# A decoder layer with routed experts: x and its gate matrices as 16-bit halves, and five shared-expert pairs among the last pipeline steps

### What is the reference?

```python
Bu_proj = (x @ B_w.T) @ C_w.T                       # 256 -> 64 -> 256
h = exclusive_scan(sigmoid(log_decay), Bu_proj)     # along the 128 rows
x = layernorm(x + sigmoid(x @ gate_w.T + gate_b) * h)

Sim = x@w1 + (ctx@w2).T + (x*w3) @ ctx.T + b_sim    # per sequence, 128 x 128
hq  = softmax(Sim, axis=2) @ ctx
hc  = softmax(max(Sim, axis=2), axis=1) @ x
x = layernorm(x + concat([x, hq, x*hq, x*hc]) @ W_qv + b_qv)

shared = (silu(x @ sw1) * (x @ sw3)) @ sw2          # 256 -> 512 -> 256
logits = x @ router_w.T + experts_bias              # 8 experts, the best 2 are taken
moe = sum over the 2 of softmax weight * expert(x)  # each like the shared one
x = layernorm(x + shared + moe)
```

### What was edited?

Four things change. x transposed and the two matrices of x, times 2^8, are split into 16-bit high and low halves, and the two products of x take three 16-bit matmuls each where one f32 matmul stood. ScalarE makes the high half of x, GpSimd the low half, one pair ahead. The shared expert's first pairs, now five, begin in the last three steps of the pipeline, in TensorE's order ahead of or between that step's own work; their loads no longer wait behind the padding. One pair less is left for the tail, and the rows that the tail takes as extras are spread over four places in place of three. Buffers and PSUM banks are moved to make room (x has two buffers, not three).

```diff
-FILL = 4
+FILL = 5
-        g_ps, u_ps = bank(1, 2), bank(3, 2)
+        g_ps, u_ps = bank(1, 2), bank(4, 2)
-        x_sb = a.ring(3, W2)
+        x_sb = a.ring(2, W2)
+        xT16 = a.take(W2).bitcast(F16).rearrange("p (a n) -> p a n", a=2)
-        gm = a.take(DC * 512).rearrange("p (c n) -> p c n", c=DC)
+        gm = a.take(DC * 512).bitcast(F16).rearrange("p (a c n) -> p a c n", a=2, c=DC)
-        EXTRA = (6, 12, 18)
+        EXTRA = (5, 10, 15, 20)
...
 @block.sync, for i in STEPS
+                if i == NP:
+                    sp.wait_ge(addx_s, NP)
+                    for q in range(3):
+                        load_first(q)
...
-            for q in range(3):
-                load_cx(q)
+            for q in range(3, FILL):
+                load_first(q)
             sp.wait_ge(cnti_s, 1)
...
-            load_cx(3)
             sp.wait_ge(table_s, 1)
...
 @block.gpsimd, for i in range(-1, NP + 6), behind scatter(e, 1)
+                if real(i + 1):
+                    pool.wait_ge(xThi_s, i + 2)
+                    g.tensor_tensor(xT16[:, 1, :], xT_sb[(i + 1) % 2], xT16[:, 0, :], ALU.subtract).then_inc(xTlo_s, 1)
                 if real(c):
                     norm_pool(pool, mv2, mv2_s, nrm2, ve2_s, rs2_s, mr2_s, nb2_s, x2_s, c)
...
 @block.scalar
+            s_.activation(gm[:, 0, :, 0:D], gw_raw, ACT.Copy, scale=WSCALE).then_inc(gm_s, 1)
...
+                if i in (NP + 1, NP + 2):
+                    c_tanh(i - NP - 1)
+                    c_hi(i - NP - 1)
+                if i == NP + 3:
+                    c_y(0)
+                    c_tanh(2)
...
+                if real(i + 1):
+                    act.wait_ge(xT_in[(i + 1) % 2], 16 * turn(i + 1, 2) + 16)
+                    wait(act, gate_mm, i + 1)
+                    s_.copy(xT16[:, 0, :], xT_sb[(i + 1) % 2]).then_inc(xThi_s, 1)
...
 @block.vector
+                if i == NP + 1:
+                    c_stt1(0)
+                    c_stt2(0)
+                if i == NP + 2:
+                    c_lo(0)
+                    c_stt1(1)
+                    c_stt2(1)
+                if i == NP + 3:
+                    c_lo(1)
+                    c_stt1(2)
...
 @block.tensor, for i in STEPS
+                if i == NP + 1:
+                    pe.wait_ge(wlo_s, UNITS)
+                    pe.wait_ge(th_s, NP)
+                    c_g(0)
+                    pe.wait_ge(hqT_s, NP)
+                    pe.wait_ge(hc_s, NP)
+                    c_u(0)
+                if i == NP + 2:
+                    c_up(1)
+                if i == NP + 3:
+                    c_g(2)
...
-                    pe.wait_ge(xT_in[a % 2], 16 * turn(a, 2) + 16)
+                    pe.wait_ge(xTlo_s, a + 1)
...
-                            last = mm(bp_ps[:, s, :], part(xT_sb[a % 2], ch, s), gm[:, ch, D:2 * D], start=ch == 0, stop=ch == DC - 1)
+                            for k, (pa, pw) in enumerate(PARTS):
+                                last = mm(bp_ps[:, s, :], part(xT16[:, pa, :], ch, s), gm[:, pw, ch, D:2 * D],
+                                          start=ch == 0 and k == 0, stop=ch == DC - 1 and k == 2)
...
-                            last = mm(gate_ps[:, s, :], part(xT_sb[a % 2], ch, s), gm[:, ch, 0:D],
-                                      start=a == 0 and ch == 0, stop=a > 0 and s == 1 and ch == DC - 1)
+                            for k, (pa, pw) in enumerate(PARTS):
+                                last = mm(gate_ps[:, s, :], part(xT16[:, pa, :], ch, s), gm[:, pw, ch, 0:D],
+                                          start=a == 0 and ch == 0 and k == 0, stop=a > 0 and s == 1 and ch == DC - 1 and k == 2)
...
+                if i == NP + 2:
+                    c_down(0)
+                if i == NP + 3:
+                    c_u(2)
...
-            for q in range(FILL + 1):
-                if q < FILL:
-                    c_up(q)
-                if q >= 1:
-                    c_down(q - 1)
+            c_down(1)
+            for q in range(3, FILL):
+                c_up(q)
+                if q == 3:
+                    pe.wait_ge(place_s, NP // 2)
+                    pe.wait_ge(count_s, NP // 2)
+                c_down(q - 1)
+            c_down(FILL - 1)
 
             pe.wait_ge(table_s, 1)
```

More of the change, by code:

```diff
@@ L88, in bank @@
             return ps[:, i * 512:(i + n) * 512]
-        x1T_ps = bank(0)
-        x2T_ps = bank(1).bitcast(F16)
+        x1T_ps = bank(1)
+        x2T_ps = bank(0).bitcast(F16)
         gate_ps = bank(2).rearrange("p (s n) -> p s n", s=2)
@@ L104, in build, with cy_ps @@
         apow_ps, gm_ps = bank(6)[:, 0:D], [bank(7)[:, 0:D], bank(5)[:, 0:D]]
-        g_ps, u_ps = bank(1, 2), bank(3, 2)
-        ty_ps = bank(5, 2).rearrange("p (h n) -> p h n", h=2)[:, :, 0:D]
-        cy_ps = [bank(7), bank(5)]
+        g_ps, u_ps = bank(1, 2), bank(4, 2)
+        ty_ps = bank(6, 2).rearrange("p (h n) -> p h n", h=2)[:, :, 0:D]
+        def cy_ps(q):
+            return bank(6) if q == 0 else bank((3, 0)[q % 2])
         wall = sb("wall", [P, UNITS, 2, H], F16)
@@ L122, in build @@
         ones_b = sb("ones_b", [P, P], BF16)
+        scales_b = sb("scales_b", [3, P], BF16)
         iota8 = sb("iota8", [P, E])
@@ L176, in build @@
         dest = sb("dest", [P, TU, 2], U32)
-        AREA = 22750
+        AREA = 22686
         area = sb("area", [P, AREA])
         a = Arena(area, 0, AREA)
-        x_sb = a.ring(3, W2)
-        c_sb = a.ring(4, W2)
+        x_sb = a.ring(2, W2)
+        xT16 = a.take(W2).bitcast(F16).rearrange("p (a n) -> p a n", a=2)
         xT_sb = a.ring(2, W2)
-        cT_sb = a.ring(2, W2)
         th = a.take(W2)
         bpw = a.take(W2)
-        gm = a.take(DC * 512).rearrange("p (c n) -> p c n", c=DC)
+        gm = a.take(DC * 512).bitcast(F16).rearrange("p (a c n) -> p a c n", a=2, c=DC)
         apow = a.take(D)
         x1pre = a.take(W2)
+        c_sb = a.ring(4, W2)
+        cT_sb = a.ring(2, W2)
         qT = a.take(W2)
@@ L212, in build @@
         bias_part = [wx[0:1, 0, k, :].bitcast(BF16) for k in range(2)] + [wx[0:1, 1, 0, :].bitcast(BF16)]
+        gw_raw = x2T[0].bitcast(F32).rearrange("p (c n) -> p c n", c=DC)
         Bw_sb = x1[0][0:S, 0:D]
@@ L221, in build @@
         ysh = f.ring(FILL, W2)
-        tge = f.take(NT * E).rearrange("p (j e) -> p j e", e=E)
-        tmask = f.take(E * E).rearrange("p (a b) -> p a b", b=E)
         r = Arena(area, f.at, AREA)
@@ L228, in build @@
         tthg = r.take(2 * H)
+        tge = tthg[:, 0:NT * E].rearrange("p (j e) -> p j e", e=E)
+        tmask = tthg[:, NT * E:NT * E + E * E].rearrange("p (a b) -> p a b", b=E)
         th32 = r.take(2 * H)
@@ L239, in build @@
         k1_in, k2_in = sems("k1_in k2_in")
-        x_in = [sem(f"x_in{i}") for i in range(3)]
+        x_in = [sem(f"x_in{i}") for i in range(2)]
         c_in = [sem(f"c_in{i}") for i in range(4)]
@@ L254, in build @@
         out_done = [sem(f"out_done{i}") for i in range(2)]
-        pool_k, exp_s, rw_s, bias_in_s, part_s, rest_s, dk_s, set_mm, apow_s, gm_s, wplus_s, pad_s = sems(
-            "pool_k exp_s rw_s bias_in_s part_s rest_s dk_s set_mm apow_s gm_s wplus_s pad_s")
+        pool_k, exp_s, gmlo_s, xThi_s, xTlo_s, rw_s, bias_in_s, part_s, rest_s, dk_s, set_mm, apow_s, gm_s, wplus_s, pad_s = sems(
+            "pool_k exp_s gmlo_s xThi_s xTlo_s rw_s bias_in_s part_s rest_s dk_s set_mm apow_s gm_s wplus_s pad_s")
         whi_s, wlo_s = sems("whi_s wlo_s")
@@ L283, in build @@
         K1 = [(decay[:, 0, :], log_decay), (bias_in[:, 0:D], gate_b), (bias_in[:, D:2 * D], b_qv), (ident[:, :], c_ident),
-              (Bw_sb, Bw), (CwT_sb, CwT), (gm[:, :, 0:D], gwT.rearrange("(c p) n -> p c n", p=P))]
+              (Bw_sb, Bw), (CwT_sb, CwT), (gw_raw, gwT.rearrange("(c p) n -> p c n", p=P))]
         K2 = [(tri[:, :], c_tri), (wsim_sb[:, :, :], w_sim), (bsim_sb[:, :], b_sim.partition_broadcast(P)),
@@ L349, in load_x @@
             def load_x(p):
-                load(x_sb[p % 3], x, p).then_inc(x_in[p % 3], 16)
+                load(x_sb[p % 2], x, p).then_inc(x_in[p % 2], 16)
             def load_c(p):
@@ L374, in _, with load_cx, load_first @@
             load_c(1)
-            load_x(2)
             load_c(2)
+            def load_cx(q):
+                wait(sp, cu_mm, q - 2)
+                sp.dma_start(cxT[q % 3], x2Td[q]).then_inc(cx_in[q % 3], 16)
+            def load_first(q):
+                sp.wait_ge(x2T_out[q % 2], 16 * turn(q, 2) + 16)
+                load_cx(q)
             for i in STEPS:
                 c, d = i - 2, i - 4
+                if i == NP:
+                    sp.wait_ge(addx_s, NP)
+                    for q in range(3):
+                        load_first(q)
                 if SPARE <= i < SPARE + E:
@@ L384, in _ @@
                 if real(i) and real(i + 2):
-                    sp.wait_ge(gate_mm, i + 1)
+                    sp.wait_ge(xTlo_s, i + 1)
                     load_xT(i + 2)
@@ L392, in _ @@
```

(163 more changed lines are left out.)

### What does the profiler show before the change?

One profiled execution on the slowest core, in us unless ns is written; L12 is line 12 of the kernel. 1 busy time (PEld: TensorE's weight loads), 2 busy tenths in 40 slices (PEclk: granted clock), 3 DMA queues, 4 the chain that ended last, 5 costly groups with the idle time before them and its releaser, 6 DMA issues.

```text
span 1404.8 us, 32775 instructions
## 1 busy us (share of the span) xinstructions
PE 1326.8 (94%) x10495; PEld 1121.4 (80%) x10496; DVE 884.3 (63%) x2231; ACT 617.9 (44%) x1108; POOL 563.7 (40%) x827
## 2 busy tenths in 40 slices
PE   4999999999999977799999999999999998999995
PEld 2688888888888866588888888888888887888874
DVE  3678888888887655345545445454454547777786
ACT  2566656656666533233333333333333334444443
POOL 1235666666666645022232232222322234444443
PEclk9999999999999988899999999999999999999998
DMA  6345665655544313233222222222222316655542
GB/s 192 112 143 160 199 200 181 193 176 166 187 145 136 106 68 137 69 71 74 64 68 65 65 67 64 65 68 65 67 65 65 85 60 206 190 167 180 182 143 68
DMA packets 201024, 167.98 MB, mean 120 GB/s; under 512 B 113954, under 2 KB 160804, under 8 KB 200932
## 3 DMA queue, kind: packets, MB, share of 16 engines
q1 hardware_dynamic: 178036, 122.80, 31.6%
q0 software_dynamic: 12960, 35.54, 7.3%
q10 hardware_dynamic: 9936, 8.46, 1.8%
HBM read 83.18 MB, written 64.91 MB: 105 GB/s over the span
## 4 chain that ended last, share of the span: by engine, by line
PE 52%; POOL 21%; issue 16%; DVE 6%; ACT 2%; DMA 1%; SPq 1%; ACTq 0%; POOLq 0%; DVEq 0%
PE ps L1166 31%; PE ps L1229 13%; POOL expert_rows L506 8%; POOL nrm L484 3%; POOL area L520 2%; PE ps L1190 2%; POOL area L528 2%; POOL nrm L486 1%; DVE area L929 1%; POOL nrm L488 1%; DVE area L989 1%; POOL nrm L481 1%; PE ps L1057 1%; DVE area L977 1%; PE ps L1069 1%
## 5 line engine op out<-in xcount | busy, mean ns | idle before, releaser
L1166 PE MATMUL ps<-area,wall 128*128 128x256 f16 x4944 | 564.3, 274 | 20.0 <-DMA area<-x_cols 9.0
L1166 PEld LDWEIGHTS ps<-area,wall 128*128 (+1 forms) x4944 | 482.1, 98 | 87.8 <-issue 20.1
L968 DVE SCALAR_TENSOR_TENSOR area<-area,ps 128x1024 f32<-128x1024 f32 x71 | 86.7, 1221 | 196.3 <-ACT area L693 187.9
L1229 PE MATMUL ps<-wall,area 128*128 x1704 | 197.7, 273 | 2.8 <-issue 2.7
L1229 PEld LDWEIGHTS ps<-wall,area 128*128 128x128 f16 x1704 | 165.4, 98 | 26.2 <-issue 7.2
L543 POOL DMA_INDIRECT expert_out<-area,dest x142 | 138.8, 978 | 81.7 <-POOL dest L538 50.0
L685 ACT CAST area<-area 128x1024 f16<-128x1024 f32 x71 | 74.2, 1045 | 207.5 <-DVE area L962 207.5
L538 POOL TENSOR_TENSOR dest<-second,area 128x2 uint32<-128x2 uint32 x71 | 14.0, 198 | 369.8 <-ACT area L689 333.3
L506 POOL DMA_INDIRECT expert_rows<-area,posr x128 | 128.4, 1003 | 32.6 <-issue 32.6
L965 DVE TENSOR_TENSOR area<-area 128x1024 f16<-128x1024 f32 x71 | 87.0, 1226 | 80.1 <-ACT area L685 80.1
L693 ACT ACTIVATE area<-ps 128x1024 f32<-128x1024 f32 x71 | 72.7, 1024 | 140.9 <-PE ps L1166 140.9
(11 more groups left out here) (155 smaller groups left out, 2019.1 us busy)
## 6 DMA issues: line engine op xcount, KB each, us to landing
area<-expert_out SPq DMA_DIRECT2D x64, 256.0 KB, 3.9
area<-in_wunits SPq DMA_DIRECT2D x54, 256.0 KB, 3.1
area<-in_xT SPq DMA_DIRECT2D x32, 256.0 KB
area<-in_x SPq DMA_DIRECT2D x32, 256.0 KB, 2.9
area<-in_cT SPq DMA_DIRECT2D x32, 256.0 KB, 3.5
area<-in_ctxt SPq DMA_DIRECT2D x32, 256.0 KB, 3.0
x_rows<-area SPq DMA_DIRECT2D x32, 256.0 KB
x_cols<-area SPq DMA_DIRECT2D x32, 256.0 KB, 3.8
```

What stands on the lines that cost most here:

```text
L968: v.scalar_tensor_tensor(out=tthg, in0=tthg, scalar=1.0, in1=g_ps, op0=ALU.add, op1=ALU.mult).then_inc(thg_s, 1)
L1166: last = mm(acc_ps[:, hch * TR:(hch + 1) * TR], wunit(e, w * DC + ch, pw, hch * P, (hch + 1) * P), xT[:, at:at + TR], start=ch == 0 and k ...
L1229: last = mm(ty_ps[:, h, :], thT[c.slot(2)][:, pa, at:at + P], wdown(ec, hch, pw), start=hch == 0 and k == 0, stop=hch == HC - 1 and k == 2)
```

### How long did it take before?

| | before |
|---|---|
| time, median of 3 (lowest to highest) | 1406.93 us (1406.37 to 1410.29) |
| profiled execution | 1407.08 us, span 1404.8 us |
| TensorE (PE) busy | 1326.8 us, 94% |
| weight loads (PEld) busy | 1121.4 us, 80% |
| VectorE (DVE) busy | 884.3 us, 63% |
| ScalarE (ACT) busy | 617.9 us, 44% |
| GpSimd (POOL) busy | 563.7 us, 40% |
| chain that ended last, by engine | PE 52%, POOL 21%, issue 16%, DVE 6% |

### What happened to the run time?

| | before | after |
|---|---|---|
| time, median (20 runs each) | 1407.03 us | 1410.24 us |
| span of the profiled execution | 1404.8 us | 1408.2 us |

A forecast was written before the change was run, and what follows sets the result against it. TensorE was taken to set the pipeline's pace. 55 us for dearer products plus 3 us for interplay and splitting, less 7 us at the first tile and 8 us in the tail, gave +43 us: 1450 us, range 1432 to 1463 us.

The forecast's parts named there:

- Two large terms of the sum: On TensorE, 55 us lost by dearer products of x; on GpSimd and ScalarE, new work fitting, with 3 us added.
- the third: Behind the pipeline, gains of 7 us before the first tile and 8 us in the tail.
- a chance of 0.02: Whole kernel: the chance given to the same time, beside 0.06 for faster and 0.92 for slower.
- The price of the products: TensorE's two products of x: each loses 0.89 us, a step 1.78 us, 57 us over 32 pairs, 55 counted.
- eight of them take 1.73 us, 0.216 us each: TensorE's f32 matmuls in a product of x: eight in 1.73 us, against 24 16-bit ones in 2.62 us.
- fit into the lengthened step: GpSimd's new subtraction and ScalarE's new copy should find room in a pipeline step that TensorE makes 1.78 us longer.
- 3 us for all interplay: Added for the interplay of GpSimd's subtraction and ScalarE's copy, and for splitting the matrices ahead of the first product.
- The gains behind the pipeline: After the pipeline: 7 us from an earlier first tile and 8 us from a shorter tail.
- 7 us for the first tile: With fill pairs done early, the tile starts about two microseconds behind its loads at the earliest, winning 7 us.
- 8 us for one shared pair less in the tail: The tail loses 48 and 24 matmuls, 7.86 us, taken as 8 us won.
- The rival I named: GpSimd's chain sets the step, longer products vanish in TensorE's hidden waits, only gains remain: about 1394 us; faster had 0.06.

### Why was the prediction wrong, though its direction came true?

I forecast 1450 us (+43 us) and measured 1410.24 us (+3 us). Two large terms of the sum were wrong, in opposite directions, and the third was about right. That the kernel came out slower at all is luck: the time that I forecast was to be lost on TensorE, and TensorE's work became shorter. The 3 us are what is left of a loss of 20.7 us, which came mainly by GpSimd, once a gain of 18.4 us is taken off. If a change of less than 2% is called the same, the two kernels are the same, and to that I gave a chance of 0.02.

**The price of the products was read with the wrong sign.** The first step that failed was "eight of them take 1.73 us, 0.216 us each": I took the profile's count of 8 for eight f32 matmuls. The source has four, two sequences by two halves of the columns, and an f32 matmul leaves two records. One f32 matmul of 256 columns takes 1.73 / 4 = 0.43 us, and the three 16-bit ones that replace it 3 x 0.109 = 0.33 us. A product went from 1.73 to 1.31 us and TensorE's work in a step got 0.84 us shorter, where I had it 1.78 us longer; over 32 pairs, 27 us less work instead of 57 us more. The page FP8 and Floating Point Precision of the Trainium skill (TensorE Precision Notes) says that true FP32 takes four passes through the array; the two rates here, 0.43 against 0.109 us, agree with it. The count of the loops in the source would have shown it without the page.

**The main cause of the time that was lost is GpSimd's new subtraction.** The second step that failed was that it would "fit into the lengthened step", with 3 us for all interplay: the step was not lengthened on TensorE, and GpSimd had no room for the subtraction. With all else as in the change, cutting it to 2 columns took the kernel from 1410.24 to 1389.92 us: 20.3 us. Cutting ScalarE's new copy instead gave 4.5 us. The profile shows the way it acts. In the steady steps GpSimd runs its instructions one behind the other, with two waits for answers to its own work, after the change 1.79 us for ScalarE and about 2 us for VectorE. Before the change TensorE paced the step at 15.0 us, and GpSimd's loop was close behind it, with about 0.46 us to spare. The subtraction takes 1.17 us, and GpSimd's other instructions and its wait for VectorE became together about half a us longer: its loop became 16.2 us long while TensorE's work fell to about 14.2 us. So the shorter products paid only where GpSimd had no rows to scatter yet: 3.6 us in the five steps from the second to the seventh pair. The next 21 steps lost 24.9 us.

**The gains behind the pipeline were sized about right.** I counted 7 us for the first tile, whose loads TensorE now waits for, and 8 us for one shared pair less in the tail. The traces give 9.3 and 7.2 us, the first with a higher granted clock in that stretch (0.90 against 0.81), which I had not counted on. With the products put back in f32 and no halves made, the kernel took 1389.51 us, 18.4 us less than before the change.

**The rival I named was half of the truth.** I said that the step could be set by the chain through GpSimd, and gave it 1394 us because nothing would then be lost. After the change GpSimd's loop did set the step, but the change puts an instruction into that very loop. Before the change it did not: TensorE had no gap, and the steps took as long ahead of the seventh pair, where GpSimd had no rows to scatter, as behind it (15.1 us from the second pair on, and 15.0 us). The chain of waits does not tell the two cases apart. From 200 to 420 us it ran through GpSimd before the change:

```profile
by line: issue 40.8%; POOL expert_rows L506 24.0%; POOL nrm L484 9.6%; POOL area L520 8.7%; POOL area L528 7.0%; POOL nrm L486 4.3%; POOL nrm L488 3.0%; POOL nrm L481 2.9%; POOLq L294 0.1%; POOLq L514 0.1%
```

and just so with the subtraction cut to 2 columns, where GpSimd had room and TensorE's waits were for ScalarE:

```profile
by line: issue 42.4%; POOL expert_rows L514 23.5%; POOL nrm L491 9.3%; POOL area L528 8.7%; POOL area L540 7.1%; POOL nrm L493 3.1%; POOL nrm L495 2.9%; POOL nrm L488 2.3%; POOL area L535 1.6%; POOLq L300 0.1%; POOLq L522 0.1%
```

**The sum with measured terms.** Laid pairs and one pair less in the tail -18.4 us; halves made and unused +31.5 us (products in f32); 16-bit products in place of the f32 ones -10.8 us. These are the steps from one measured kernel to the next, so they add up by construction: +2.3 us against the kernel before of those runs (1407.89 us), where the change itself measured +3.2 us against 1407.03 us.

**What stays open.** Without the subtraction the steps still took 15.4 us, not TensorE's 14.2, up to the 28th pair, and 14.4 us behind it, where VectorE and ScalarE have no more expert weights to split. With the whole subtraction the same difference of 1.0 us stands there (16.2 and 15.2 us). The trace without the subtraction has TensorE waiting for a selector that ScalarE makes from VectorE's answers. Whether the weight splits on VectorE are the reason was not isolated, since it doesn't decide between the causes above.

### What carries over to other kernels?

Before a matmul is priced from a profile, check the count in the row against the loops in the source: here an f32 matmul left two records, and the whole sign of the estimate hung on it. When the busiest engine has no gap, a second engine's loop can be close behind it; the chain of waits does not tell how close. Compare the second engine's waits with the shortest that they can be: that difference (here about 0.46 us a step) is the estimate of what can be added to it for nothing, and an instruction of 1.17 us was too much. A change that helps in one stage and hurts in another shows up as no change: timed apart, one part gave 18 us to keep and the other 21 us to undo.

### What did the runs show of the hardware?

GpSimd's subtraction also slowed VectorE. The product of two f32 tiles that VectorE makes in each step took 691 to 694 ns in all 32 steps before the change. After it, the same instruction, by its line:

```profile
L930 DVE TENSOR_TENSOR area<-area x32: 691/693/2229, 44.1 to 533.4; 128x512 f32<-128x512 f32 x32
```

(shortest, median and longest in ns). One that began at 311.15 us, 0.03 us behind GpSimd's subtraction of 1.16 us, took 1.69 us:

```profile
311.15 1.69 DVE L930 TENSOR_TENSOR area<-area 128x512 f32<-128x512 f32 x1 [0.46 <-ACT area L669]
```

It ended 0.56 us behind the subtraction, a little less than its own 0.69 us. GpSimd's next instruction (312.24 us, line 488) took 0.65 us, against 0.2 us in the steps between, and ended 0.05 us behind VectorE's. In those steps another product of two tiles on VectorE (line 919) took 1.19 us, against 0.19 us before the change. With the subtraction cut to 2 columns the two took at most 0.77 and 0.24 us.

The page SBUF — State Buffer of the Trainium skill (Who interferes with whom) states an exclusive lock: a VectorE instruction with two inputs in SBUF contends with a GpSimd instruction that reads SBUF, and the one issued first blocks the other for its whole length. The instructions above agree. In the six longest ones (2.22 to 2.23 us) VectorE's record begins 0.50 us ahead of the subtraction's and still ends 0.56 us behind it, so the order of the records does not show which was first.

How much of the 20.3 us came by this way, and how much by GpSimd's own order, was not measured apart. Of the 1.2 us by which the steps grew, the subtraction's 1.17 us less the 0.46 us to spare are 0.7 us; the rest is in GpSimd's longer instructions and waits, which such blocking may explain.
